# A recurrent attention stage between two feed-forward layers on eight cores: the second product on GpSimd, the keys' reciprocal and quotient in SBUF, and a new order of the products

### What does this kernel compute?

```python
# x: (8, 4096, 1024), one sequence for each core
x = x + 0.5 * ffn(layernorm(x))     # 8-bit activations, ternary weights, inner width 4096
x = x + attn(layernorm(x))
x = x + 0.5 * ffn(layernorm(x))

def attn(x):                         # L = 4096 rows, D = 1024
    V = x
    K = exp(x @ Wk1.T + bk1)
    K_cum = cumsum(K, axis=1) + 1e-06
    S = cumsum(K * V, axis=1) / K_cum
    Q = sigmoid(x @ Wq1.T + bq1)
    O_ar = S * Q
    E = concat([0, V[:, 1:] - O_ar[:, :-1]])
    K2 = sigmoid((shifted(x) @ Wk2.T + bk2) * 0.02 / 32)
    S2 = cumsum(K2 * E, axis=1)
    Q2 = concat([0, (Q * 0.02 / 32)[:, :-1]])
    return (O_ar + S2 * Q2) @ Wproj.T + bproj
```

### Which lines change?

GpSimd gets a new product `second_out` (second sum times query), in place in SBUF, where VectorE had it into PSUM. The reciprocal of the keys' sum and its product with the value sum stay in the SBUF tile of the keys' scan instead of PSUM bank 0/1. The sigmoids are computed as sigmoid, so the products that added 1 become plain products. Within VectorE's step the product with the second keys now comes ahead of the keys' product of the next step. TensorE's projections of the keys and the second keys wait for an earlier reader of their banks. The bias of the last four tiles is added after all outputs, not in step 50; the loads of the last rows of the second feed-forward layer wait for it.

```diff
@@ -677,6 +677,8 @@
                 Y.wait_ge(d_add[t2], 2 * c + t2)
                 if c == 0:
                     Y.wait_ge(t_turn, (NA - 1, 7))
+                if c >= NC - 2:
+                    Y.wait_ge(d_bias2, 4 * NA - 1)
             if c > 0:
                 Y.wait_ge(s_xd, (f, c - 1, t2, "lin"))
             Y.then_inc(sy.dma_start(out=xp[t2][:, :], in_=src_of[f].ap()[r0:r0 + 128, :]), d_xp[t2], (f, c))
...
@@ -999,11 +1003,11 @@
             w, off = ((wk_t, 1), (wq_t, 1), (wk2_t, 0))[wi]
             if s >= 2:
                 if wi == 0:
-                    T.wait_ge(v_mix, (s - 2, "oa"))
+                    T.wait_ge(v_kv, s - 2)
                 elif wi == 1:
                     T.wait_ge(v_scankv, s - 2)
                 else:
-                    T.wait_ge(v_mix, (s - 2, "ob"))
+                    T.wait_ge(v_scan2, s - 2)
             elif wi == 0:
                 T.wait_ge(v_evac, (0, NC - 1, 0, s))
             elif wi == 1:
...
@@ -1549,31 +1552,34 @@
                 V.wait_ge(g_kcc, s - 8)
             if s < 3:
                 V.wait_ge(t_down, (0, NC - 1, 1, r))
+            else:
+                V.wait_ge(v_mix, (s - 3, "oa"))
             V.then_inc(ve.tensor_tensor_scan(out=KB_[r][:, :], data0=bank(b), data1=ones[:, 0, 0:1].to_broadcast([128, AT]),
                                              initial=kcc[:, dc:dc + 1], op0=ALU.add, op1=ALU.bypass), v_scank, s)
 
         def first_out(s):
 
-            r, b = s % 3, s % 2
+            r = s % 3
             V.wait_ge(s_rec, s)
             V.wait_ge(v_scankv, s)
-            V.then_inc(ve.tensor_tensor(out=bank(b), in0=KV[r][:, :], in1=bank(b), op=ALU.mult), v_mix, (s, "s"))
+            V.then_inc(ve.tensor_tensor(out=KB_[r][:, :], in0=KV[r][:, :], in1=KB_[r][:, :], op=ALU.mult),
+                       v_mix, (s, "s"))
             V.wait_ge(v_mix, (s, "s"))
             if s >= 3:
                 V.wait_ge(g_oac, s - 3)
             else:
                 V.wait_ge(s_round, (0, NC - 1, NP - 1))
                 V.wait_ge(v_tq, (0, NC - 1, NP - 1))
-            V.then_inc(ve.scalar_tensor_tensor(out=OA[r][:, 1:AT + 1], in0=TQ[r][:, 1:AT + 1], scalar=1.0,
-                                               in1=bank(b), op0=ALU.add, op1=ALU.mult), v_mix, (s, "oa"))
+            V.then_inc(ve.tensor_tensor(out=OA[r][:, 1:AT + 1], in0=TQ[r][:, 1:AT + 1], in1=KB_[r][:, :], op=ALU.mult),
+                       v_mix, (s, "oa"))
 
         def second_key(s):
 
             e, b = s % 2, s % 2
             V.wait_ge(s_k2, s)
             V.wait_ge(g_e, (s, "e"))
-            V.then_inc(ve.scalar_tensor_tensor(out=bank(4 + b), in0=bank(4 + b), scalar=1.0, in1=EB[e][:, :],
-                                               op0=ALU.add, op1=ALU.mult), v_mix, (s, "k2"))
+            V.then_inc(ve.tensor_tensor(out=bank(4 + b), in0=bank(4 + b), in1=EB[e][:, :], op=ALU.mult),
+                       v_mix, (s, "k2"))
 
         def second_sum(s):
 
...
@@ -1583,30 +1589,22 @@
             if c > 0:
                 V.wait_ge(g_s2c, s - 8)
             if s >= 3:
-                V.wait_ge(g_s2c, s - 3)
+                V.wait_ge(g_q2, s - 3)
             else:
                 V.wait_ge(t_down, (0, NC - 1, 1, 6 + r))
             V.then_inc(ve.tensor_tensor_scan(out=K2[r][:, :], data0=bank(4 + b), data1=ones[:, 0, 0:1].to_broadcast([128, AT]),
                                              initial=s2c[:, dc:dc + 1], op0=ALU.add, op1=ALU.bypass), v_scan2, s)
 
-        def second_out(s):
-
-            r, b = s % 3, s % 2
-            V.wait_ge(v_scan2, s)
-            V.wait_ge(g_tq0, s)
-            V.then_inc(ve.scalar_tensor_tensor(out=bank(4 + b), in0=TQ[r][:, 0:AT], scalar=1.0, in1=K2[r][:, :],
-                                               op0=ALU.add, op1=ALU.mult), v_mix, (s, "q2"))
-
         def both_out(s):
 
             c, dc = divmod(s, 8)
-            r, b = s % 3, s % 2
-            V.wait_ge(v_mix, (s, "q2"))
+            r = s % 3
+            V.wait_ge(g_q2, s)
             if c >= 2:
                 V.wait_ge(t_out, (c - 2, 7))
             elif c == 0:
                 forms_saved(V)
-            V.then_inc(ve.scalar_tensor_tensor(out=OB[c % 2][:, dc, :], in0=bank(4 + b), scalar=K2SCALE / 4.0,
+            V.then_inc(ve.scalar_tensor_tensor(out=OB[c % 2][:, dc, :], in0=K2[r][:, :], scalar=K2SCALE,
                                                in1=OA[r][:, 1:AT + 1], op0=ALU.mult, op1=ALU.add),
                        v_mix, (s, "ob"))
 
...
@@ -1658,16 +1655,14 @@
                 first_out(s)
             if s == 0:
                 row_stats(NC - 1, 1)
-            if s > 0:
-                second_out(s - 1)
             if s + 1 < NA * 8:
                 key_sum(s + 1)
             if s > 0:
                 both_out(s - 1)
+            if live:
+                second_key(s)
             if s + 1 < NA * 8:
                 key_product(s + 1)
-            if live:
-                second_key(s)
             if 8 <= s < 13:
                 row_factors(NC - 1, 1, s - 8)
             if NA * 8 - 9 <= s < NA * 8:
...
@@ -1852,18 +1847,18 @@
             r, b = s % 3, s % 2
             S.wait_ge(t_proj, (c, dc, 1))
             if s >= 3:
-                S.wait_ge(v_mix, (s - 3, "q2"))
+                S.wait_ge(g_q2, s - 3)
                 S.wait_ge(g_tqc, s - 3)
             else:
                 first_tq(S, s)
-            S.then_inc(se.activation(out=TQ[r][:, 1:AT + 1], in_=bank(2 + b), func=AF.Tanh, scale=0.5,
+            S.then_inc(se.activation(out=TQ[r][:, 1:AT + 1], in_=bank(2 + b), func=AF.Sigmoid,
                                      bias=bsb[:, dc:dc + 1]), s_q, s)
 
         def evac_k2(s):
             c, dc = divmod(s, 8)
             r, b = s % 3, s % 2
             S.wait_ge(t_proj, (c, dc, 2))
-            S.then_inc(se.activation(out=bank(4 + b), in_=bank(4 + b), func=AF.Tanh, scale=0.5 * K2SCALE,
+            S.then_inc(se.activation(out=bank(4 + b), in_=bank(4 + b), func=AF.Sigmoid, scale=K2SCALE,
                                      bias=bsb[:, 16 + dc:17 + dc]), s_k2, s)
 
         def out_copy(c, u, b):
...
@@ -1880,14 +1875,13 @@
             r = s % 3
             S.wait_ge(v_scank, s)
             S.wait_ge(g_kcc, s)
-            S.then_inc(se.activation(out=KB_[r][:, :], in_=KB_[r][:, :], func=AF.Ln, scale=2.0, bias=c_2eps),
+            S.then_inc(se.activation(out=KB_[r][:, :], in_=KB_[r][:, :], func=AF.Ln, bias=c_eps),
                        s_rec, (s, "ln"))
 
         def recip_exp(s):
             r = s % 3
             S.wait_ge(s_rec, (s, "ln"))
-            S.wait_ge(v_kv, s)
-            S.then_inc(se.activation(out=bank(s % 2), in_=KB_[r][:, :], func=AF.Exp, scale=-1.0), s_rec, s)
+            S.then_inc(se.activation(out=KB_[r][:, :], in_=KB_[r][:, :], func=AF.Exp, scale=-1.0), s_rec, s)
 
         between = {1: (0, 6), 2: (0, 8), 3: (0, 10), 4: (0, 13), 5: (0, 12), 6: (0, 15), 8: (1, 6), 9: (1, 8),
                    10: (1, 10), 11: (1, 13), 12: (1, 12), 13: (1, 15)}
...
@@ -2014,10 +2008,7 @@
             ti = 4 * c + t4
             if hf_ == 1:
                 G.wait_ge(s_out, (c, u))
-                if c < NA - 1:
-                    G.wait_ge(d_bias, 4 * NA - 5)
-                else:
-                    G.wait_ge(d_bias2, 4 * NA - 1)
+                G.wait_ge(d_bias, 4 * NA - 5)
                 G.then_inc(ge.dma_start(out=x1_hbm.ap()[ti * 128:(ti + 1) * 128, :], in_=OUT[ti % 2][:, :],
                                         accum_op=ALU.add), d_add[ti % 2], ti)
 
...
@@ -2031,6 +2022,14 @@
         def second_carry(q):
             G.wait_ge(v_scan2, q)
             G.then_inc(ge.tensor_copy(out=s2c[:, q % 8:q % 8 + 1], in_=K2[q % 3][:, AT - 1:AT]), g_s2c, q)
+
+        def second_out(q):
+
+            r = q % 3
+            G.wait_ge(v_scan2, q)
+            G.wait_ge(g_tq0, q)
+            G.wait_ge(g_s2c, q)
+            G.then_inc(ge.tensor_tensor(out=K2[r][:, :], in0=TQ[r][:, 0:AT], in1=K2[r][:, :], op=ALU.mult), g_q2, q)
 
         def difference(q):
             qd, qr = q % 8, q % 3
...
@@ -2091,6 +2090,7 @@
                 value_carry(s)
             if s > 0:
                 second_carry(s - 1)
+                second_out(s - 1)
             if s < NA * 8:
                 difference(s)
             if c + 1 < NA and dc == 1:
...
@@ -2103,12 +2103,12 @@
                 query_carry(s + 1)
             for unit in units.get(s, ()):
                 add_out(*unit[:2])
-            if (c, dc) == (NA - 2, 2):
-                for t4 in range(4):
-                    G.wait_ge(d_xt[t4], NA - 1)
-                    bias_add(4 * NA - 4 + t4, d_bias2)
         for u in range(8):
             add_out(NA - 1, u)
+        for i in range(2):
+            G.wait_ge(d_add[i], 4 * NA - 2 + i)
+        for ti in range(4 * NA - 4, 4 * NA):
+            bias_add(ti, d_bias2)
         for c in range(1, NC):
             for p in range(NP):
```

(16 more changed lines are left out.)

### Where does the old version spend its time?

One profiled execution on the slowest core, in us unless ns is written; L12 is line 12 of the kernel. 1 busy time (PEld: TensorE's weight loads), 2 busy tenths in 40 slices (PEclk: granted clock), 3 DMA queues, 4 the chain that ended last, 5 costly groups with the idle time before them and its releaser, 6 DMA issues.

```text
span 3424.5 us, 62642 instructions; the slowest of 8 cores (3403.6 to 3424.5 us)
## 1 busy us (share of the span) xinstructions
PE 3197.9 (93%) x23254; PEld 2268.8 (66%) x23254; DVE 2546.3 (74%) x4625; ACT 1782.6 (52%) x2495; POOL 697.5 (20%) x1382
## 2 busy tenths in 40 slices
PE   1667999999999999998999988999999999999999
PEld 1545777777777777764444436777777777777775
DVE  4865777777777766657999986777777777777775
ACT  7773444444444444446899964444444444444442
POOL 0000000000000000002444531333333333333331
PEclk9988999999999999999999999999999999999999
DMA  9776622222222222183234455244444444444443
GB/s 305 246 223 176 165 69 69 67 68 67 68 68 69 68 62 63 50 147 92 47 60 87 67 94 142 69 130 124 135 133 127 129 125 127 128 125 139 129 128 133
DMA packets 120409, 386.80 MB, mean 113 GB/s; under 512 B 14896, under 2 KB 37424, under 8 KB 111408
## 3 DMA queue, kind: packets, MB, share of 16 engines
q1 hardware_dynamic: 102576, 340.84, 32.0%
q0 software_dynamic: 17536, 41.95, 9.5%
HBM read 306.20 MB, written 101.71 MB: 119 GB/s over the span
## 4 chain that ended last, share of the span: by engine, by line
PE 76%; DVE 11%; ACT 4%; issue 4%; DMA 4%; SPq 1%; POOL 1%; DVEq 0%; POOLq 0%; ACTq 0%
PE ps L854 22%; PE ps L840 22%; PE ps L875 13%; PE ps L909 10%; PE ps L1018 5%; PE ps L1037 2%; DVE hring L1318 1%; DMA stg<-wgt 1%; DMA half<-wdt 1%; DMA x1s<-out 1%; PE ps L924 1%; SPq L526 1%; DVE tq L1361 1%; DVE pp L1292 1%; DVE kk L1589 1%
## 5 line engine op out<-in xcount | busy, mean ns | idle before, releaser
L840 PE MATMUL ps<-aq,wg 128*128 128x256 bf16 x7936 | 955.0, 274 | 21.8 <-DVE pp L1292 11.9
L854 PE MATMUL ps<-aq,wu 128*128 128x256 bf16 x7936 | 948.8, 273 | 15.0 <-DVE hring L1318 15.0
L840 PEld LDWEIGHTS ps<-aq,wg 128*128 128x128 fp8e4 x7936 | 776.8, 98 | 191.4 <-issue 33.6
L854 PEld LDWEIGHTS ps<-aq,wu 128*128 128x128 fp8e4 x7936 | 775.8, 98 | 110.4 <-issue 20.1
L1788 ACT ACTIVATE pp<-pp 128x512 f32<-128x512 f32 x496 | 311.3, 628 | 896.9 <-DVE pp L1292 896.7
L1292 DVE TENSOR_TENSOR pp<-ps,cgb 128x512 f32<-128x512 f32 x496 | 339.6, 685 | 429.6 <-PE ps L840 428.0
L875 PE MATMUL ps<-wd,hring 128*128 128x512 fp8e4 x2048 | 480.1, 382 | 22.0 <-ACT wd L1697 11.4
L1318 DVE TENSOR_TENSOR hring<-ps,pp 128x512 f32<-128x512 f32 x496 | 340.1, 686 | 152.3 <-PE ps L854 99.1
L1797 ACT ACTIVATE pp<-hring 128x512 f32<-128x512 f32 x496 | 312.4, 630 | 265.7 <-DVE hring L1318 265.7
L909 PE MATMUL ps<-wdf,hring 128*128 128x512 fp8e4 x1680 | 402.4, 380 | 0.0
L1793 ACT CAST hring<-tq 128x512 bf16<-128x512 int32 x512 | 310.5, 618 | 159.0 <-DVE tq L1361 157.7
(11 more groups left out here) (164 smaller groups left out, 3155.2 us busy)
## 6 DMA issues: line engine op xcount, KB each, us to landing
wdf<-wdf SPq DMA_DIRECT2D x120, 512.0 KB, 3.8
wdf<-wdf SPq DMA_DIRECT2D x120, 384.0 KB, 3.4
stg<-wut SPq DMA_DIRECT2D x21, 1024.0 KB, 8.2
stg<-wgt SPq DMA_DIRECT2D x16, 1024.0 KB, 29.4
stg<-wdt SPq DMA_DIRECT2D x16, 1024.0 KB, 14.5
xr<-x SPq DMA_DIRECT2D x32, 512.0 KB, 4.9
x1s<-xr SPq DMA_DIRECT2D x32, 512.0 KB, 2.6
x1s<-bpr POOLq DMA_DIRECT2D x32, 512.0 KB, 7.9
```

The source lines that it names most:

```text
L840: mm = te.matmul(out=ps[:, k, t2 * CT:(t2 + 1) * CT], lhsT=cols(WG, ic, i0), rhs=aq[c % 2][:, ic, :], start=(ic == 0), stop=(ic == 7))
L854: mm = te.matmul(out=ps[:, 2 + k, t2 * CT:(t2 + 1) * CT], lhsT=cols(WU, ic, i0), rhs=aq[c % 2][:, ic, :], start=(ic == 0), stop=(ic == 7))
```

### How fast was the old version?

| | us |
|---|---|
| median of 3 runs | 3421.05 |
| lowest and highest run | 3420.5 and 3455.82 |
| profiled execution, its own time | 3425.52 |
| span of its slowest core in the trace | 3424.5 |
| spans of the eight cores | 3403.6 to 3424.5 |
| busy in the span: TensorE | 3197.9 (93%) |
| busy in the span: VectorE | 2546.3 (74%) |
| busy in the span: ScalarE | 1782.6 (52%) |
| busy in the span: GpSimd | 697.5 (20%) |

### Faster or slower?

New time over old: 1.0141, so slower.

| | before | changed |
|---|---|---|
| undisturbed runs, us | 3420.5 and 3421.05 ahead of the prediction | 3468.22, 3468.44, 3470.11 |
| median of all runs, us | 3421.05 (three, ahead of the prediction), 3438.44 (four, with a later one of 3684.33) | 3469.28 (four, one of them 3566.59) |
| span of the slowest core, us | 3424.5 | 3467.4 |
| spans of the eight cores, us | 3403.6 to 3424.5 | 3460.1 to 3467.4 |
| busy: TensorE, VectorE, us | 3197.9, 2546.3 | 3220.2, 2524.2 |

The ratio of the changed kernel to the one before, measured side by side, is 1.0141 (95% interval 1.0114 to 1.0169): slower by 1.4%. GpSimd gained 128 us of busy time, VectorE lost only 22.

The account below looks back on a forecast made before the run. TensorE was taken to bound the middle of the attention stage, VectorE its start, and one 31.98 us output DMA its end. Gains of 15 + 4 + 3 less 3 make 19 us: 3402 us, range 3385 to 3420.

Parts of the forecast that it names:

- The stall from the bias additions: Near the attention stage's end, four bias additions of step 50 queue ahead of an output DMA; moving them returns 15 us.
- The difference ends about 0.5 us later: In each attention step, GpSimd's product delays the difference about 0.5 us; of VectorE's 0.69 us saved, some 0.3 is left.
- In the middle it gives nothing: In the attention stage's middle, where TensorE is busy 63.46 of 64 us, moving the product off VectorE gains nothing.
- VectorE now wants it earlier: In VectorE's attention step, the difference is wanted earlier and VectorE waits for it; no separate size given.
- TensorE's wait for the cast: In the attention stage's middle, TensorE's 0.55 us wait for the cast may double in each chunk: minus 3 us.
- The way to the other side: GpSimd's product delays difference, cast, carries: nearly 1 us in most attention steps, 45 us; 3450 us; over 1% slower 0.04.

### Why was the prediction wrong?

It said 3402 us, range 3385 to 3420, with a chance of 0.04 for slower by over 1%; the kernel took 3469 us, slower by 1.4%.

The main cause: moving the second product to GpSimd ahead of the difference closed a ring over VectorE and GpSimd, work of which each piece waits for the one ahead. It takes 8.25 us; an ordinary step of before took 7.32 us, VectorE's own list of work. Part of the ring's length is that VectorE and GpSimd hold each other up where both read SBUF. The ring is scan of the second keys, carry copy, product, difference, second keys' product, keys' product, value scan, scan again. With the product alone put back on VectorE the kernel took 3417 us. The stage holds 64 steps, so 63 from the first scan to the last, and 63 times 0.93 us is 59 us. That is what the change costs apart from the moved bias: 3469 us against 3410 with the bias alone moved, and 543.0 against 482.4 us from the first to the last scan of the second keys. Steps longer than the ordinary one add 21 to 23 us in both kernels.

Point by point:

- **The stall from the bias additions was read rightly, but was worth 10 us and not 15.** The prediction took an output DMA of 31.98 us near the stage's end to be held up by four bias additions issued just before it. With only these moved behind all outputs the kernel took 3407 to 3411 us, ratio 0.9970, and TensorE was busy 63.03 of 64 us in the stretch where it had been busy 50.45. On the profiled slowest core the stage became 14.4 us shorter (496.8 to 482.4 us from the first to the last scan of the second keys), as the prediction read it there. But on the other cores of the same execution the step with the stall was 3 to 13 us shorter than on this one, and most undisturbed executions took 4 to 9 us less than the profiled 3425.5: the 15 us were read from one core of a longer execution.
- **"The difference ends about 0.5 us later", of which VectorE was to lose some 0.4 of the 0.69 us it gained, is the step that failed.** Instead of a gain of 0.3 us in some steps, nearly every step lost 0.93 us. Before, from the end of the second keys' scan (1800.23 + 1.26) to the end of the difference (1803.09 + 1.51) it was 3.11 us; in the changed kernel, from 1806.35 to 1810.71, it is 4.36 us, 1.25 later. The estimate took GpSimd's product at 1.51 us, and left the difference and the carry copy as they were. In the trace the product takes 1.74 us, the difference 1.58 for 1.51, and the carry copy 0.50 for 0.18. And the 0.5 us were set against one product taken from VectorE, not against the whole turn back to the next scan, in which VectorE waits 1.16 us for the difference.
- **One reason for the length is that VectorE and GpSimd held each other up.** The change turned three VectorE instructions, the quotient, the first output and the sum of both outputs, into ones that read two SBUF tiles, and in a step each of them meets one of GpSimd's. A GpSimd instruction that begins second ends late: the carry copy began at 1806.48, the quotient ended at 1806.94, the copy at 1806.98; the product meets the first output, the difference the sum. With the quotient and the first output reading one operand from PSUM again, the copy took 185 ns, the product 1271 and the difference, which now began ahead of the sum, 1269, and the kernel took 3420 us (ratio 0.9999), 49 us less. The Trainium skill says the same on the page "SBUF — State Buffer", section "Who interferes with whom": "A DVE instruction with two SBUF inputs contends with a GpSimd instruction that reads SBUF". By the same section of the Trainium skill it is an exclusive lock, and "Issue order, not op shape, decides who blocks"; the trace agrees, since a difference that started 0.49 us ahead of VectorE's sum of both outputs kept its 1.27 us while the sum took 1.33 for 0.69.
- **"In the middle it gives nothing" left out that it could take.** The prediction looked at each engine's load against TensorE's 63.46 of 64 us and found VectorE lighter. It did not add up the ring. An estimate from the timelines, with its own 1.51 us for the product: scans 2.5, copy and hand-overs 0.7, product 1.5, difference 1.5, the two VectorE products 1.4, about 7.6 us. That is already more than the 7.32 us of most steps, and any delay on it then counts in full, in every step.
- **The order of the products was mentioned ("VectorE now wants it earlier") but got no price of its own; putting it back was worth 38 us.** With the keys' product put behind the second keys' product, its 0.69 us lies on the ring, behind the wait for GpSimd. With the old order alone put back the kernel took 3429.6 to 3433.0 us (ratio 1.0034), and the wait for the difference fell from 52.2 to 17.5 us.
- **TensorE's wait for the cast was named, but much too small.** The prediction let 0.55 us a chunk double. The waits went from 7.7 us in all to 30.1 us in seven, up to 6.0 us one; the cast stands behind product and difference on GpSimd. In such a wait of 4.01 us the granted clock of TensorE fell to 0.50, and the next eight matmuls took 3.57 us for 1.91; the step with the wait takes 10.3 to 10.4 us in the middle chunks, for 8.25.
- **The way to the other side was the right mechanism.** It said that GpSimd's product would delay difference, cast and carries so much that nearly 1 us would be lost in most steps, 45 us in all, and end at 3450 us; slower by over 1% had a chance of 0.04. Measured are 0.93 us in an ordinary step, 59 us in all, against 10 gained. It gave no reason why the delay should be that large.

The three recoveries, 52, 49 and 38 us, do not add up: each one brings an ordinary step to 7.53, 7.59 and 7.45 us, near VectorE's own 7.32, and below that a shorter ring wins nothing more. For the same reason none of them is the share of one cause. What they show is that most of the loss needed all three: the product on GpSimd, VectorE's products of two SBUF tiles beside it, and the keys' product on the ring. Some of it does not: 7, 10 and about 20 us of the 59 stay lost in the three kernels. With the same work on the same engines but the difference formed ahead of the product, the kernel took 3430.5 to 3436.4 us, so the load of GpSimd is not the main cause.

How much the other parts do by themselves (TensorE's earlier release of the PSUM banks, the sigmoid in place of tanh) was not tried. ScalarE still loads its function tables twice a step in both kernels, 1283 ns each.

### What carries over to other kernels?

When work moves from a full engine to an idle one, follow the longest closed path of one loop turn through all engines, and set it against the pace of the busiest engine; shares of busy time do not show it. A product that nobody in the ring waits for goes behind the one that somebody waits for, on both engines. And before two engines are made to run side by side, look at where the operands of both lie: two SBUF operands on VectorE cost GpSimd, or VectorE, nearly the whole time that the two instructions overlap, here 0.3 to 0.6 us each time.

### What did the runs show of the hardware?

- VectorE's instructions with two SBUF tiles and GpSimd's instructions held each other up, and in the trace the one that began second grows longer where one might look for idle time before it: GpSimd's product 1271 to 1732 ns, its one-column copy 185 to 495 ns, VectorE's sum of both outputs 689 to 1228 ns. In the steps shown each grew by about 0.15 us less than the two overlap: the copy by 0.32 in 0.46 us, the product by 0.47 in 0.61, the sum by 0.64 in 0.78. Even a one-column copy of 0.18 us is held up.
- Already in the kernel before, the difference took 1.51 us beside VectorE's product of the query and the second sum, two SBUF tiles; when it met none it took 1.27.
- Accumulating DMAs can hold up a later one: behind four bias additions of 512 KB each, issued from 1956.24 us on, an output addition of 512 KB issued at 1965.13 us landed at 1997.1 us, after 32 us where the median of such additions is 6.0. With the four moved away no engine waited for it, and the kernel gained 10 us. Whether the later one waits for its turn in the queue or for a share of the bandwidth, no run shows.
